# Head-major order of the attention weights and of the stored values in the second cross attention, and a reordered start of the scan stage

**Profile.** One profiled execution on the slowest core, in us unless ns is written; L12 is line 12 of the kernel. 1 busy time (PEld: TensorE's weight loads), 2 busy tenths in 40 slices (PEclk: granted clock), 3 DMA queues, 4 the chain that ended last, 5 costly groups with the idle time before them and its releaser, 6 DMA issues. The chain is left out here.

```text
span 3017.4 us, 43284 instructions
## 1 busy us (share of the span) xinstructions
PE 2541.4 (84%) x13043; PEld 1493.8 (50%) x13058; DVE 2387.0 (79%) x3741; ACT 1724.2 (57%) x3383; POOL 2069.8 (69%) x1801
## 2 busy tenths in 40 slices
PE   7969999899699768888888888778999999995555
PEld 5646666566466433333333333323666676663222
DVE  5879999566344399999999999994787778776887
ACT  7847777544132266665665666644555555553665
POOL 5539999477466549999999999981555555554544
PEclk9979999899799879999999999989999999997555
DMA  5901111011255254333343433423343343430000
GB/s 184 408 20 23 24 23 20 8 43 43 66 165 160 88 196 160 149 140 152 144 152 129 168 141 126 158 95 118 123 143 126 126 132 126 143 101 19 18 17 21
DMA packets 221763, 331.76 MB, mean 110 GB/s; under 512 B 44561, under 2 KB 185126, under 8 KB 195762
## 3 DMA queue, kind: packets, MB, share of 16 engines
q1 hardware_dynamic: 210882, 311.47, 30.3%
q0 software_dynamic: 9088, 16.94, 1.6%
q10 hardware_dynamic: 1584, 0.79, 0.1%
HBM read 231.45 MB, written 99.50 MB: 110 GB/s over the span
## 5 line engine op out<-in xcount | busy, mean ns | idle before, releaser
L1813 POOL TENSOR_TENSOR s_drive<-s_du,s_b_sb 128x1024 f32<-128x1024 f32 x256 | 599.3, 2355 | 30.8 <-DVE s_state_ps L2167 30.3
L2276 PE MATMUL s_y_ps<-s_read,w_ident 128*128 128x512 f32 x832 | 450.9, 673 | 156.6 <-DVE s_read L2180 156.2
L2167 DVE TENSOR_TENSOR_SCAN s_state_ps<-s_decay_ps,s_drive 128x512 f32<-128x512 f32 x416 | 486.9, 1216 | 41.6 <-ACT s_decay_ps L1966 31.5
L1966 ACT ACTIVATE s_decay_ps<-s_delta,neg_rate 128x508 f32<-128x508 f32 x512 | 345.3, 684 | 284.8 <-DVE s_state_ps L2167 235.8
L2276 PEld LDWEIGHTS s_y_ps<-s_read,w_ident 128*128 128x128 f32 x832 | 159.5, 205 | 417.9 <-DVE s_read L2180 260.4
L2604 POOL TENSOR_TENSOR c_p<-c_p,c_norm 128x1232 f32<-128x1232 f32 x64 | 179.0, 2796 | 155.8 <-DVE c_norm L2753 155.8
L2180 DVE TENSOR_TENSOR s_read<-s_state_ps,s_c_sb 128x1024 f32<-128x1024 f32 x208 | 254.7, 1225 | 7.2
L1421 POOL DMA_INDIRECT m_y_scratch<-e_y,e_index x156 | 152.6, 978 | 96.2 <-DVE e_y L1467 54.3
L2750 DVE TENSOR_REDUCE c_norm<-c_p 128x16 f32<-128x1232 f32 x64 | 143.4, 2241 | 91.1 <-ACT c_p L2669 91.1
L742 ACT ACTIVATE b_pT<-b_turn_ps 77x512 f32<-77x512 f32 x256 | 144.6, 592 | 74.2 <-PE b_turn_ps L871 74.2
L2821 PE MATMUL c_f_ps<-c_ctxT,w_c_wqk 128*128 128x308 f32 x512 | 171.3, 428 | 8.3 <-ACT c_made L2655 8.1
(11 more groups left out here) (394 smaller groups left out, 6401.8 us busy)
## 6 DMA issues: line engine op xcount, KB each, us to landing
s_b_sb<-s_bc_scratch SPq DMA_DIRECT2D x64, 1024.0 KB, 4.7
s_c_sb<-s_bc_scratch SPq DMA_DIRECT2D x64, 1024.0 KB, 4.6
c_vp_scratch<-c_made SPq DMA_DIRECT2D x38, 1024.0 KB, 4.3
c_vp<-c_vp_scratch SPq DMA_DIRECT2D x64, 576.0 KB, 4.1
m_rows_scratch<-fill SPq DMA_DIRECT2D x33, 1040.0 KB, 26.8
e_w<-in_m_we_dram SPq DMA_DIRECT2D x39, 384.0 KB, 3.1
e_xg<-m_rows_scratch SPq DMA_DIRECT2D x39, 260.0 KB, 3.4
s_read<-m_y_scratch SPq DMA_DIRECT2D x32, 256.0 KB, 3.1
```

The costliest lines, as they stand in the source:

```text
L1813: nc.gpsimd.tensor_tensor(drive[:, (g * states + n) % drives, :, :], du[:, s, :, :], b_sb[:, n, :].unsqueeze(1).broadcast_to([128, halves, ...
L1966: nc.scalar.activation(decay[:, m, :, 1:], delta[:, s, m, :].rearrange("p (b t) -> p b t", t=T)[:, :, 1:], ACT.Exp, scale=core.neg_rate[:, ...
L2167: nc.vector.tensor_tensor_scan(home[:, h, :], decay[:, h, :, :].rearrange("p b t -> p (b t)"), drive[:, (g * states + n) % drives, h, :], ...
L2276: last = nc.tensor.matmul(y_ps[:, m, :], core.ident[:, :], read[:, r % deep, m, :], start=False, stop=False)
```

**Timings so far.**

| what | value |
|---|---|
| median of three runs | 3017.48 us (3015.05 to 3019.96) |
| the profiled execution | 3019.98 us, span 3017.4 us, granted clock 0.911 |
| stage c, first and last `divide` | starts at 2098.7 and 2740.9 us |
| TensorE / VectorE / ScalarE / GpSimd busy, 2500 to 2600 us | 97.41 / 79.69 / 58.16 / 54.74 of 100 us |
| the same, 2700 to 2720 us | 14.72 / 17.93 / 7.26 / 13.76 of 20 us |
| store of a lot of values, issue to landing | 4.3 us, 1024 KB, 38 of them |
| load of a batch's values, issue to landing | 4.1 us, 576 KB, 64 of them |
| ScalarE's two copies of the first folded values (`take_values(0)`), 1071.09 us | 1.09 us |

**Task.**

```python
def _L1_xattn_ref(query, key, value, Wq, bq, Wk, bk, Wv, bv, Wo, bo, ln_gamma, ln_beta):
    N_HEAD, MODEL_DIM, KEY_DIM, VALUE_DIM = (16, 128, 64, 64)
    ...
    q = (query @ Wq + bq).reshape(b, sq, N_HEAD, KEY_DIM)
    k = (key @ Wk + bk).reshape(b, key.shape[1], N_HEAD, KEY_DIM)
    v = (value @ Wv + bv).reshape(b, value.shape[1], N_HEAD, VALUE_DIM)
    scores = jnp.einsum('bqhd,bkhd->bhqk', q, k) / TEMP
    attn = jax.nn.softmax(scores, axis=-1)
    out = jnp.einsum('bhqk,bkhd->bqhd', attn, v).reshape(b, sq, N_HEAD * VALUE_DIM)
    out = out @ Wo + bo + residual
    ...
    return (out - mu) * jax.lax.rsqrt(var + EPS) * ln_gamma + ln_beta
```

**Modification.** The columns of `p` (and the rows of the value scratch) go from order (context row, head) to order (head, context row). `lower` then writes contiguously and `sums` reads contiguously; `divide` broadcasts along the innermost dimension. The store of a lot now writes 128-float pieces (512 B) instead of 2048-float rows, with one DMA per batch that the lot touches; loads keep their shape. At the start of stage s the folded bias goes to a PSUM tile of its own (`decay` instead of `f1_ps`), and ScalarE copies it and the first folded values ahead of `take_root(0)`.

```diff
--- before.py
+++ after.py
@@ -2020,19 +2020,19 @@
 
             take_query(0)
             take_query(1)
+            act.wait_ge(offset_ready.sem, offset_ready.at(0, 1))
+            nc.scalar.activation(core.w["c_bo"][:, :], decay[:, 0, 0, :], ACT.Copy).then_inc(offset_taken.sem, 1)
+            take_values(0)
             take_root(0)
-            normalise(0, 0)
-            act.wait_ge(offset_ready.sem, offset_ready.at(0, 1))
-            nc.scalar.activation(core.w["c_bo"][:, :], f1_ps[:, 0:128], ACT.Copy).then_inc(offset_taken.sem, 1)
             act.wait_ge(bias_ready.sem, bias_ready.at(0, 1))
             for m in range(2):
                 last = nc.scalar.activation(core.key_bias[:, fold_blocks * m:fold_blocks * (m + 1)],
                                             decay[:, m, 1, 0:fold_blocks], ACT.Copy)
             last.then_inc(bias_taken.sem, 1)
+            normalise(0, 0)
+            take_keys(0)
             take_root(1)
             copy_xT(0, 0)
-            take_keys(0)
-            take_values(0)
             normalise(1, 1)
             copy_conv(0, 0, 0)
             copy_conv(0, 0, 1)
@@ -2141,6 +2141,7 @@
             fold(1)
             combine(3)
             refine(1)
+            dve.wait_ge(offset_taken.sem, offset_taken.at(0, 1))
             dve.wait_ge(bias_taken.sem, bias_taken.at(0, 1))
             nc.vector.memset(decay[:, :, :, 0:1], 0.0).then_inc(decay_cleared.sem, 1)
             for g in range(4, NG):
@@ -2335,13 +2336,14 @@
             def fold_offset():
                 pe.wait_ge(fold_laid.sem, fold_laid.at(0, 3))
                 for b in range(fold_blocks):
-                    nc.tensor.matmul(f1_ps[:, 0:128], spread_bv[:, b, :], wvo[:, fold_blocks + b, :],
+                    nc.tensor.matmul(decay[:, 0, 0, :], spread_bv[:, b, :], wvo[:, fold_blocks + b, :],
                                      start=(b == 0), stop=False)
-                nc.tensor.matmul(f1_ps[:, 0:128], core.ident[:, :], core.w["c_bo"][:, :],
+                nc.tensor.matmul(decay[:, 0, 0, :], core.ident[:, :], core.w["c_bo"][:, :],
                                  start=False, stop=True).then_inc(offset_ready.sem, 1)
 
             def fold_bias():
                 pe.wait_ge(query_taken.sem, query_taken.at(0, 2))
+                pe.wait_ge(offset_taken.sem, offset_taken.at(0, 1))
                 for h in range(2 * fold_blocks):
                     b, rows = h // 2, head_rows(h)
                     last = nc.tensor.matmul(decay[:, h % 2, 1, b:b + 1], wqk[rows, b, :],
@@ -2375,7 +2377,6 @@
             fold_keys(0)
             turn(0, 0)
             project_conv(0, 0, 0)
-            pe.wait_ge(offset_taken.sem, offset_taken.at(0, 1))
             project_conv(0, 0, 1)
             project_res(0, 0, 0)
             project_res(0, 0, 1)
@@ -2436,7 +2437,7 @@
         inner_mv = sb("c_inner_mv", [128, 2, 2])
         spare = sb("c_spare", [128, 1])
         first_gap = sb("c_first_gap", [128, B])
-        vp_dram = nc.dram_tensor("c_vp_scratch", [B * S2, heads * 128], F32, kind="Internal").ap()
+        vp_dram = nc.dram_tensor("c_vp_scratch", [B, rows, 128], F32, kind="Internal").ap()
 
         s_ps = ps("c_s_ps", [128, banks, 512])
         turn_ps = ps("c_turn_ps", [128, 2, 512])
@@ -2489,7 +2490,16 @@
         def lot_width(j):
             return min(128, B * S2 - 128 * j)
 
-        key_no, value_no, x_no = {}, {}, {}
+        def pieces(j):
+
+            first, stop = 128 * j, 128 * j + lot_width(j)
+            return [(b, max(first, b * S2), min(stop, (b + 1) * S2)) for b in range(first // S2, (stop - 1) // S2 + 1)]
+
+        def stored_upto(j):
+
+            return sum(16 * len(pieces(n)) for n in range(j % 2, j + 1, 2))
+
+        turn_no, key_no, value_no, x_no = {}, {}, {}, {}
         plan = {}
         front = 0
         for i in range(-begin, B + 2):
@@ -2536,23 +2546,26 @@
             def store_lot(j):
                 done = value_no[parts * j + parts - 1]
                 sp.wait_ge(front_taken.sem, front_taken.at(done, 1))
-                sp.dma_start(vp_dram[128 * j:128 * j + lot_width(j), :], made[0:lot_width(j), j % 2, :]
-                             ).then_inc(lot_out[j % 2].sem, 16)
+                for b, first, stop in pieces(j):
+                    sp.dma_start(
+                        vp_dram[b, :, :].rearrange("(h s) d -> s h d", s=S2)[first - b * S2:stop - b * S2, :, :],
+                        made[first - 128 * j:stop - 128 * j, j % 2, :].rearrange("s (h d) -> s h d", d=128)
+                    ).then_inc(lot_out[j % 2].sem, 16)
 
             def load_values(i):
                 last = ((i + 1) * S2 - 1) // 128
                 for j in (last - 1, last):
                     if j >= 0:
-                        sp.wait_ge(lot_out[j % 2].sem, lot_out[j % 2].at(j // 2, 16))
+                        sp.wait_ge(lot_out[j % 2].sem, lot_out[j % 2].first + stored_upto(j))
                 slot = vp_in[i % vp_slots]
                 if i >= vp_slots:
                     sp.wait_ge(y_ready.sem, y_ready.at(i - vp_slots, 1))
                     sp.wait_ge(slot.sem, slot.at(i // vp_slots, 0))
                 whole = 128 * (lumps - 1)
-                own = vp_dram[i * S2:(i + 1) * S2, :].rearrange("s (h d) -> (s h) d", d=128)
                 sp.dma_start(vp[:, i % vp_slots, 0:lumps - 1, :],
-                             own[0:whole, :].rearrange("(c p) d -> p c d", p=128)).then_inc(slot.sem, 16)
-                sp.dma_start(vp[0:last_lump, i % vp_slots, lumps - 1, :], own[whole:rows, :]).then_inc(slot.sem, 16)
+                             vp_dram[i, 0:whole, :].rearrange("(c p) d -> p c d", p=128)).then_inc(slot.sem, 16)
+                sp.dma_start(vp[0:last_lump, i % vp_slots, lumps - 1, :],
+                             vp_dram[i, whole:rows, :]).then_inc(slot.sem, 16)
 
             def step(i):
                 for j in range(lots):
@@ -2600,8 +2613,8 @@
 
             def divide(i):
                 pool.wait_ge(norm_steps.sem, norm_steps.at(i, 2))
-                whole = p[:, i % p_slots, :].rearrange("p (s h) -> p s h", h=heads)
-                nc.gpsimd.tensor_tensor(whole, whole, norm[:, i % 2, :].unsqueeze(1).broadcast_to([128, S2, heads]),
+                whole = p[:, i % p_slots, :].rearrange("p (h s) -> p h s", s=S2)
+                nc.gpsimd.tensor_tensor(whole, whole, norm[:, i % 2, :].unsqueeze(2).broadcast_to([128, heads, S2]),
                                         ALU.mult).then_inc(divided.sem, 1)
 
             def first_root(g):
@@ -2651,7 +2664,7 @@
                 j, n = unit // parts, unit % parts
                 act.wait_ge(front_ready.sem, front_ready.at(mine, 1))
                 if n == 0 and j >= 2:
-                    act.wait_ge(lot_out[j % 2].sem, lot_out[j % 2].at(j // 2, 0))
+                    act.wait_ge(lot_out[j % 2].sem, lot_out[j % 2].first + stored_upto(j - 2))
                 nc.scalar.activation(made[0:lot_width(j), j % 2, 512 * n:512 * (n + 1)],
                                      f_ps[0:lot_width(j), mine % 2, :], ACT.Copy).then_inc(front_taken.sem, 1)
 
@@ -2739,7 +2752,7 @@
                 if i >= p_slots:
                     dve.wait_ge(p_turned.sem, p_turned.at(i - p_slots, 3))
                 nc.vector.tensor_tensor(
-                    p[:, i % p_slots, :].rearrange("p (s r j) -> p r j s", r=banks, s=S2), scores,
+                    p[:, i % p_slots, :].rearrange("p (r j s) -> p r j s", r=banks, s=S2), scores,
                     top[:, :].rearrange("p (r j) -> p r j", r=banks).unsqueeze(3).broadcast_to(
                         [128, banks, per, S2]), ALU.subtract).then_inc(lowered.sem, 1)
 
@@ -2747,7 +2760,7 @@
                 dve.wait_ge(exped.sem, exped.at(i, 1))
                 if i >= 2:
                     dve.wait_ge(divided.sem, divided.at(i - 2, 1))
-                nc.vector.tensor_reduce(norm[:, i % 2, :], p[:, i % p_slots, :].rearrange("p (s h) -> p h s", s=S2),
+                nc.vector.tensor_reduce(norm[:, i % 2, :], p[:, i % p_slots, :].rearrange("p (h s) -> p h s", s=S2),
                                         AX.X, ALU.add).then_inc(norm_steps.sem, 1)
                 dve.wait_ge(norm_steps.sem, norm_steps.at(i, 1))
                 nc.vector.reciprocal(norm[:, i % 2, :], norm[:, i % 2, :]).then_inc(norm_steps.sem, 1)
```

**Estimate beforehand.** The prediction took TensorE to set the pace in the steady part of stage c, with VectorE waited for only in the last steps. Its terms, -8 - 1 - 0.5 + 2.8, gave about -7 us, so 3010.5 us, range 3001 to 3020 us.

**Effect.** The edit cost 2.8% of the run time.

The changed kernel took 3105.0 us (median; 3101.57 to 3108.15), the kernel before on the same chips 3019.24 us: ratio 1.0284, 95% interval 1.0273 to 1.0295. It is 86 us slower. The forecast was 3010.5 us.

What follows compares the result with a forecast made beforehand.

Steps and rivals of the forecast that it cites:

- 8 us less at the end of stage c: Last steps of stage c, where TensorE waits for VectorE: about 1.4 us less per step over some six steps.
- 1.5 us less elsewhere in it: Stage c before its last steps: 1 us less while TensorE sets the pace, perhaps 0.5 us less at the pipeline's head.
- 2.8 us more at the start of stage s: First square root waits for bias and value copies and a table load, until about 1067.6 us instead of 1064.79.
- the strongest rival: Warm-up of stage c: late 512 B stores cost 4.3 us on each of four lots, near 3030 us; chance of slower 0.09.
- VectorE's passes: Write of `lower` and read of `sums` in stage c: 0.83 and 0.82 us less per batch, 1.65 us together.
- The steady part: Stage c while TensorE sets the pace: 106 us of VectorE time saved over 64 batches, only 1 us of it gained.

**Why the prediction was wrong.**

The forecast was 3010.5 us, as a sum of 8 us less at the end of stage c, 1.5 us less elsewhere in it, and 2.8 us more at the start of stage s. It measured 3105.0 us against 3019.2 us before, and the main cause is stores of the values that ran on one DMA engine. Point by point:

- **The store was priced at nothing; this is the main cause.** The sum had no term for it, and the strongest rival named in its place was 512 B pieces that land late in the warm-up, at 4.3 us for each of four lots, near 3030 us. The failing step is that the cut by batch was not looked at at all: it turns one store of 128 rows into two or three of uneven row counts. A store of 59, 71 or 73 rows went at 22 GB/s with a DMA share of 0.07, which is one engine of sixteen (about 27 us for 73 rows), and one of 69 rows at 65 GB/s with a share of 0.21, which is three. A step takes 10.2 us and 39 lots serve 64 steps, so a lot is made every 16.7 us; ScalarE ran into the buffer that was still being stored, nine times, 90.9 us in total, and TensorE, busy for 97.4 us of 100 before, stood behind it. With the stores cut again at multiples of 16 rows, and nothing else altered, the kernel took 3009.8 us, 95 us less than the changed one (93 us by the two ratios, each taken against the kernel before on the same chips).
- **The piece size was the wrong suspect.** With the stores cut at multiples of 16 rows the 512 B pieces are all still there, and the kernel is faster than before (0.9975, interval 0.9965 to 0.9986). With the rows left at 8 KB and only the cut by batch made, the kernel before became 58 us slower. Piece size does act once few engines are left: one engine moved 22 GB/s in pieces of 512 B and 26 GB/s in rows of 8 KB. The losses of 95 and 58 us differ as ScalarE's waits for the store do, 90.9 us against 54.2. The slower rate is one reason; how much comes from SyncE's queue being held at issue (up to 26.5 us for one load) was not separated.
- **VectorE's passes were right.** 2257 and 2241 ns became 1441 and 1436 ns; the forecast, from the passes of the same size in the earlier cross attention, was 1427 and 1419.
- **The end of stage c came out right, in part by luck.** The prediction expected VectorE to be waited for in the last steps, and some six steps to get 1.4 us shorter each, because TensorE's idle time would then be used up. With the stores cut, five steps got shorter: they took 33.9 us against 41.6 (from the start of one `divide` to that of the last), 7.7 us less where 8 were forecast. Each went from about 8.3 to 6.7 us, which is all of the 1.62 us that VectorE's two passes saved, and TensorE was still idle, busy for 22.6 of 26.9 us. VectorE's passes are on the path there, as forecast; the two errors, 1.4 for 1.6 us and six steps for five, made up for each other.
- **The steady part gave nothing, where 1.5 us were hoped for.** From the first `divide` to five before the last are 600.6 us before (2098.7 to 2699.3 us) and 600.5 us with the stores cut, although VectorE's two passes take 104 us less over the 64 batches. TensorE sets the pace, as was argued.
- **The start of stage s was right in mechanism and size.** The first square root came behind the copies of the folded values and a table load; VectorE waited 2.49 us for it, and the first scan came 66.1 us after the stage began in place of 63.6. The forecast was 2.8 us, the trace shows 2.4. With this part put back, and the stores still cut, the first scan came at 63.6 us again.

So the forecast of everything but the store, 3010.5 us, is close to what the kernel with well-cut stores took (3009.8 us); the missed term is worth about 95 us. That the two agree within 1 us is luck: the terms as the traces show them (7.7 us less, 2.3 us more, and nothing in the steady part) come to 5.4 us less, the medians differ by 7.6 us, and the interval runs from 4.2 to 10.6 us. In the profiled executions 1.8 us of the difference lies ahead of stage s, where nothing was changed.

A rule in the Trainium skill ("DMA: Bandwidth & Descriptors", section "Why a DMA increments its semaphore by 16 and not by 1") states the number of engines of a DMA: the largest one up to 16 that divides the slowest dimension of both sides. The runs agree with it for 127 rows (one engine, share 0.06), 73 (one, 0.07) and 69 (three, 0.21).

**What to carry to other kernels.**

When a change recuts a DMA, write down the row count of every piece before pricing bytes or packet sizes. A store of 128 rows (1 MB) landed in 4.3 us here; a store of 59, 71, 73 or 127 rows, none of which has a divisor from 2 to 16, ran as on one engine, 27 us for 0.6 MB. Cut uneven pieces once more, at the last multiple of 16 rows; 83 further DMAs cost nothing visible here. In the busy table, engines idle with a DMA share near 1/16 and a flat 22 or 26 GB/s are the sign of it.

**What the runs showed of the hardware.**

- One DMA engine carried 22 GB/s in pieces of 512 B (DMA share 0.07) and 26 GB/s in rows of 8 KB (share 0.06), three carried 65 GB/s (share 0.21).
- A slow store holds more than itself: a load of 576 KB issued behind it stayed 24.87 us in SyncE's queue, though it needed none of the stored rows and the DMA share of 0.07 left fifteen DMA engines free.
- The granted clock of TensorE fell while it stood still for the store: 1.00 (2.4 GHz) from 2240 to 2245 us, 0.50 (1.2 GHz) from 2250 to 2254, with TensorE busy for 1.54 of the 5 us between and not at all after them. How much of the loss this added was not measured.
- A strided f32 pass of 128x1232 elements on VectorE takes 2.24 to 2.26 us and a contiguous one 1.44 us; GpSimd's product over the same elements went from 2796 to 2249 ns when the factor was broadcast along the innermost dimension.
